# Second attention layer of a graph network: normalised rows turned first, x2 evacuated ahead of the small work

**Profile.** The page is one execution under the profiler, slowest core; times in us unless marked ns, Lnnn a source line. Parts: engine busy times, 40 slices in busy tenths (PEclk is TensorE's granted clock), DMA queues, the critical chain, the costliest instruction groups (busy, mean ns, idle before and its releaser), DMA issues. The chain is left out here.

```text
span 5070.1 us, 81958 instructions
## 1 busy us (share of the span) xinstructions
PE 3950.2 (78%) x17865; PEld 3048.2 (60%) x17865; DVE 3723.9 (73%) x13592; ACT 2798.4 (55%) x7488; POOL 2683.5 (53%) x3830
## 2 busy tenths in 40 slices
PE   7886477777777677777748888788789997998897
PEld 2464366666666555555526666666667774766665
DVE  7996599999999565555537776776679995766665
ACT  0253477777777444333325554555479994545444
POOL 0177455555555577777755555665310006777776
PEclk9998799999999766555557776886799997988988
DMA  1132677777777433333323222332146663333332
GB/s 29 34 96 71 146 239 232 234 233 227 232 230 237 129 113 112 112 112 112 112 82 93 85 85 78 88 86 80 46 164 217 216 214 119 91 97 100 101 103 76
DMA packets 486495, 666.73 MB, mean 132 GB/s; under 512 B 89971, under 2 KB 348437, under 8 KB 486266
## 3 DMA queue, kind: packets, MB, share of 16 engines
q1 hardware_dynamic: 392186, 435.25, 28.0%
q0 software_dynamic: 94080, 229.20, 15.6%
HBM read 330.39 MB, written 355.85 MB: 135 GB/s over the span
## 5 line engine op out<-in xcount | busy, mean ns | idle before, releaser
L1291 POOL DMA_INDIRECT dst_rows<-embed,gather_idx x392 | 394.3, 1006 | 187.0 <-issue 106.8
L1291 POOL DMA_INDIRECT src_rows<-embed,gather_idx x392 | 384.6, 981 | 119.4 <-issue 119.4
L1096 PE MATMUL ps_x<-w2c,e1T 128*128 128x256 f32 (+1 forms) x782 | 219.9, 421 | 252.9 <-DVE x L930 252.5
L1498 ACT COPY carry<-ps_a 32x136 f32<-32x136 f32 x392 | 103.5, 264 | 548.5 <-PE ps_a L1589 541.4
L1059 PE MATMUL ps_hth<-r,rw 128*128 128x256 f32 x1564 | 372.4, 389 | 0.6 <-ACT rw L992 0.6
L1306 POOL DMA_INDIRECT x_rows<-x_new,final_idx x196 | 196.2, 1001 | 325.2 <-DVE x_new L1459 277.2
L1797 PE MATMUL n_ps_z<-n_wsum,n_hT 128*128 128x256 f32 x1564 | 359.2, 379 | 0.3 <-DVE n_hT L1718 0.3
L1587 PE MATMUL ps_a<-vals,same_src 128*128 128x136 f32 x784 | 251.5, 417 | 129.7 <-DVE avg L1367 68.5
L1059 PEld LDWEIGHTS ps_hth<-r,rw 128*128 128x128 f32 x1564 | 308.9, 198 | 47.5 <-ACT rw L992 1.4
L1096 PEld LDWEIGHTS ps_x<-w2c,e1T 128*128 128x128 f32 (+1 forms) x782 | 149.3, 205 | 296.0 <-issue 274.5
L1628 PE MATMUL ps_kv<-qkv,cT 128*128 128x256 f32 x784 | 268.5, 504 | 71.7 <-DVE x_new L1472 63.5
(11 more groups left out here) (254 smaller groups left out, 12598.5 us busy)
## 6 DMA issues: line engine op xcount, KB each, us to landing
embed<-xt SPq DMA_DIRECT2D x260, 396.0 KB, 4.3
embed<-e SPq DMA_DIRECT2D x260, 198.0 KB, 4.5
x_rows<-x SPq DMA_DIRECT2D x130, 396.0 KB, 4.5
n_x_in<-x_rows SPq DMA_DIRECT2D x130, 396.0 KB, 3.3
xt<-in_x_dram SPq DMA_DIRECT2D x130, 384.0 KB, 3.7
out_dram<-n_o_sb SPq DMA_DIRECT2D x130, 384.0 KB, 2.3
keys<-sorted_key_rows SPq DMA_DIRECT2D x98, 256.0 KB, 3.4
krow<-key_rows SPq DMA_DIRECT2D x49, 256.0 KB, 3.2
```

What stands on the lines that cost most here:

```text
L1096: o = pe.matmul(ps_x[0:p, j, :], e1T[:, mg % 2, j, 0:p], c["w2c"][:, :], start=True, stop=True)
L1291: pool.indirect_dma_start(tile[:, slot, j, :], None, source[:, :], bass.IndirectOffsetOnAxis(idx[:, islot, kind, j:j + 1], 0)).then_inc(lo ...
L1498: nc.scalar.copy(carry[QUAD:, j, :], ps_a[QUAD:, j, 0:VW]).then_inc(carry_ready, 1)
```

**Starting point.**

| quantity | value |
|---|---|
| time, median of 3 runs | 5105.01 us (5088.5 to 5113.45) |
| the profiled execution's own time | 5071.82 us |
| its span | 5070.1 us |
| first and last copy to n2T (start), 49 copies | 2696.5 and 3676.4 us |
| TensorE busy over the span | 3950.2 us (78%) |
| VectorE busy over the span | 3723.9 us (73%) |
| ScalarE busy over the span | 2798.4 us (55%) |
| GpSimd busy over the span | 2683.5 us (53%) |

**Computes.**

```python
def gt_layer(edge_index, embeds, qT, kT, vT, ln_s, ln_b):        # D = 128, HEAD = 8, E = 25000 edges
    rows, cols = (edge_index[0], edge_index[1])
    rowE = embeds[rows]; colE = embeds[cols]
    q, k, v = (rowE @ qT), (colE @ kT), (colE @ vT)               # each reshaped to (-1, HEAD, hd)
    att = jnp.clip(jnp.einsum('ehd,ehd->eh', q, k), -10.0, 10.0)
    expAtt = jnp.exp(att)
    attNorm = jax.ops.segment_sum(expAtt, rows, num_segments=n)[rows]
    res = ((expAtt / (attNorm + 1e-08))[..., None] * v).reshape(-1, d)
    out = jax.ops.segment_sum(res, rows, num_segments=n) + embeds
    return layernorm(out) * ln_s + ln_b
...
embeds = x @ W_P_w + W_P_b + W_pos
embeds = gt_layer(..., q1, k1, v1, ln1_s, ln1_b)
embeds = gt_layer(..., q2, k2, v2, ln2_s, ln2_b)
x = x + embeds @ inv_w + inv_b              # called x2 in the kernel
h = jnp.maximum(_layernorm(x), 0.0)         # 50000 x 256
H = l2_normalize_rows(h); HtH = H.T @ H     # and a graph convolution with H after it
```

**Patch.** Only the second layer's order changes; no instruction is added or dropped, and the sizes stay. TensorE turns the normalised rows at the head of its step in place of behind the `ps_a`/`ps_hth` loop, then turns the destination rows, then the source rows (before: source, destination); the source rows now wait for `n2T` of the same step. VectorE copies `n2T` right behind `avg`, in place of behind `vals`. The x2 evacuation with its statistics moves ahead of the block that inverts the norms, fills the five small columns of x2 and scales `rw`.

```diff
@@ VectorE, step @@
                         den[:, 1, :, :].unsqueeze(3).to_broadcast([P, ET, HEADS, HD]), ALU.mult).then_inc(avg_ready, 1)
+                if last:
+                    g, mg = s - F, m - F
+                    if exists(g):
+                        need(dve, n2_turned, g + 1)
+                        need(dve, x2_mm, g)
+                        dve.tensor_copy(n2T[:, :, :], ps_r[:, :, :]).then_inc(n2T_ready, 1)
...
                         vals[:, a2, :, D:VW].unsqueeze(3).to_broadcast([P, ET, HEADS, HD]), ALU.mult).then_inc(vals_ready, 1)
-                if last:
-                    g, mg = s - F, m - F
-                    if exists(g):
-                        need(dve, n2_turned, g + 1)
-                        need(dve, x2_mm, g)
-                        dve.tensor_copy(n2T[:, :, :], ps_r[:, :, :]).then_inc(n2T_ready, 1)
...
                 else:
+                    g, mg = s - F, m - F
+                    if exists(g):
+                        need(dve, x2_mm, g + 1)
+                        need(dve, r_ready, g - 3)
+                        if not isinstance(g, int) or g >= 4:
+                            dve.wait_ge(new_stored[mg % 4], dma_count(g - 4, mg % 4, 4, 16 * ET))
+                        dve.tensor_tensor(x2[:, mg % 4, :, 0:W], ps_kv[:, :, :, :].rearrange("p j k d -> p j (k d)"),
+                                          rrow[:, mg % 8, :, EW:EW + W], ALU.add).then_inc(x2_ready, 1)
+                        need(dve, x2_ready, g + 1)
+                        tail = stats(x2[:, mg % 4, :, 0:W], 1, m, x2_stat, g)
+                    if exists(gd) or exists(g):
+                        tail.then_inc(mv_ready, 1)
 
                     g, mg = s - K, m - K
...
                         o.then_inc(rw_ready, 1)
-                    g, mg = s - F, m - F
...
-                        tail.then_inc(mv_ready, 1)
@@ TensorE, step @@
+                g, mg = s - F, m - F
+                if last and exists(g):
+                    need(pe, n_ready, g + 1)
+                    need(pe, rT_ready, g + F - B if not isinstance(s, int) else min(s - B, EG))
+                    for j in range(ET):
+                        o = pe.transpose(ps_r[:, j, :], nrmd[:, mg % 2, j, :], c["ident"][:, :])
+                    o.then_inc(n2_turned, 1)
                 g, mg = s - B, m - B
                 if exists(g):
-                    pe.wait_ge(r_loaded[mg % 8], dma_count(g, mg % 8, 8, 16 * ET))
-                    need(pe, rT_ready, g)
-                    if last:
-                        need(pe, n2T_ready, g - F + B)
-                    for j in range(ET):
-                        o = pe.transpose(ps_r[:, j, :], rrow[:, mg % 8, j, 0:D], c["ident"][:, :])
-                    o.then_inc(r_turned, 1)
                     pe.wait_ge(c_loaded[mg % 2], dma_count(g, mg % 2, 2, 16 * ET))
                     need(pe, cT_ready, g)
                     for j in range(ET):
                         o = pe.transpose(ps_c[:, j, :], crow[:, mg % 2, j, 0:D], c["ident"][:, :])
                     o.then_inc(c_turned, 1)
+                    pe.wait_ge(r_loaded[mg % 8], dma_count(g, mg % 8, 8, 16 * ET))
+                    need(pe, rT_ready, g)
+                    if last:
+                        need(pe, n2T_ready, g - F + B + 1)
+                    for j in range(ET):
+                        o = pe.transpose(ps_r[:, j, :], rrow[:, mg % 8, j, 0:D], c["ident"][:, :])
+                    o.then_inc(r_turned, 1)
...
                 g, mg = s - F, m - F
                 if last and exists(g):
-                    need(pe, n_ready, g + 1)
-                    need(pe, rT_ready, s if not isinstance(s, int) else min(s, EG))
-                    for j in range(ET):
-                        o = pe.transpose(ps_r[:, j, :], nrmd[:, mg % 2, j, :], c["ident"][:, :])
-                    o.then_inc(n2_turned, 1)
                     need(pe, n2T_ready, g + 1)
```

**Predicted.** The prediction took the loop of handovers between TensorE and VectorE to set the step: 0.52 us over 49 steps gives 25 us, or 38 us at low clock; taking about 30 us, it forecast 5075 us, range 5015 to 5125 us.

**After the run.** The kernel now needs 2.2% more time.

The changed kernel takes 5197.06 us (median of four runs, 5194.05 to 5201.1) where the kernel before took 5096.76 us in the same comparison (5076.88 to 5113.45): a ratio on record of 1.0217, 95% interval 1.0186 to 1.0249 (the two medians alone give 1.020). It is slower by about 100 us, or 2 us in each of the 49 steps.

A forecast was written before the change was run, and what follows sets the result against it.

The forecast's parts named there:

- TensorE's waits for n2T (0.78 us) and for the x2 evacuation (2.74 us) go: In each step of the changed stage, TensorE no longer stands 0.78 us for n2T and 2.74 us for x2's evacuation.
- a new wait appears ahead of the source rows: At the head of the step, source rows wait for n2T; the 2.74 us mostly move there and are not won.
- 0.52 us per step leave the path: Around the TensorE-VectorE loop, 1.96 and 0.55 us leave, x2 matmuls' 1.99 us enter; over 49 steps 25 us won.
- where the clock is low TensorE alone sets the step: In low-clock steps of the changed stage, only TensorE's 0.78 us wait for n2T goes, 38 us in all.
- about 30 us are won: Whole kernel: the gain taken, beside 25 us from the loop and 38 us if the clock were low throughout.
- the term for the clock: Changed stage: no clock effect entered the gain of about 30 us; a lower or higher clock was named only as possible.
- the way to the other side: Changed stage: idle time gathered ahead of the source rows lowers the clock, losing some 75 us; any slowdown over 0.5%: 0.18.
- a stretch at clock 0.70: Profile window with 303 matmuls in 100 us, the pace feared for most of the changed stage's 980 us.
- one at 0.83: Profile window with 439 matmuls in 130 us, the faster pace against which the 75 us loss was set.

**Why the prediction was wrong.**

The main cause of the measured outcome is TensorE's clock. The change makes TensorE wait 3.7 us for n2T straight ahead of the step's longest run of matmuls (the source-row turns, then the loop that for each of four tiles sums into `ps_a` and adds to HtH), and behind this gap nearly every loop runs at the low clock: 171 of 172 groups of four HtH matmuls took over 1.6 us, most of them 2.08 us, where the kernel before had 83 groups at about 1.13 us and 83 over 1.6 us. In the steps read, one tile of the loop takes 3.21 us at the low clock from one group to the next (3241.20 - 3237.99) and 1.72 us at the high clock (3206.49 - 3204.77), which is 6 us per step of four tiles. By this estimate the 88 further low groups cost 88 x 1.49 = 131 us, and the stretch of the second layer grew by 133 us in the trace, its granted clock falling from 0.76 to 0.68. When that gap was filled with ten matmuls without use, and nothing else was altered, the changed kernel took 0.9678 of the time of the kernel before in place of 1.0217, and 164 of 172 groups ran at 1.13 us.

What in the change makes the gap is the order on VectorE. Before, the small block of 2.4 us (norms, small columns, `rw`) stood ahead of the evacuation: with x2 at the low clock it ran while TensorE was still at x2, and TensorE waited at most 0.84 us ahead of k and v; with x2 at the high clock it held up k and v, by 2.6 to 2.75 us, and not the loop directly. Now it stands behind the evacuation, between x2 and the avg and n2T that TensorE's loop waits for, while VectorE idles for x2 (325.8 us over 49 steps, 6.6 us each) just ahead of it. With the evacuation moved ahead of the small block alone, the kernel took 1.0342 of the time before; with only that part of the change undone, it took 0.9833.

Point by point:

- That TensorE's waits for n2T (0.78 us) and for the x2 evacuation (2.74 us) go: right. The first is gone, the second is 23.4 / 42 = 0.6 us on average.
- That a new wait appears ahead of the source rows, and that most of the idle time moves there: right. It measures 154.1 us over 42 waits. What this wait would do to the matmuls behind it was not in the sum.
- That 0.52 us per step leave the path, 25 us in all: the sign was right at equal clocks, and the size was half of what was found. With the gaps of both kernels filled with matmuls without use, a step whose loop ran at the high clock took 17.2 us in the changed order and 18.2 us in the order before (medians), 1.0 us less.
- That where the clock is low TensorE alone sets the step, so that its 0.78 us wait is a pure gain: wrong. In one step at the low clock VectorE waited 7.31 us for TensorE's x2, and then TensorE 3.63 us for VectorE's n2T. The two took turns, because the small block came behind the wait that could have held it.
- That about 30 us are won: this is the step that failed. The sum counted the waits that leave and the new wait that comes, and kept the mix of clocks of the kernel before, as if the granted clock were given. The new wait put a gap ahead of the loop and so took the loops from 83 to 171 low groups of 172: the term for the clock, put at nothing in the sum, came to some 131 us by the estimate above (TensorE's busy time in the stretch grew by 93 us net), and the kernel became about 100 us slower.
- The clock was named as the way to the other side: 75 us above the forecast, 5150 us, with a chance of 0.18 for any slower outcome. The mechanism was that one; the time came 122 us above the forecast of 5075 us. The 75 us set a stretch at clock 0.70 (3.03 recorded matmuls per us) against one at 0.83, though the stage before averaged 0.76 and 3.14 per us, so that against this average 0.70 throughout would have cost only some 37 us. The changed stage fell below that stretch, to 0.68 and 2.77 matmuls per us, and to 0.65 with the evacuation moved alone.

The Trainium skill, "TensorE: Matmul & The Clock Gate", section "HAM oscillation — how this bites in real kernels", tells of a kernel that waits between bursts of matmuls and begins each burst at the low clock again. These traces agree in that the gap of 3.7 us recurs in every step and every loop behind it is low. They differ in that in 22 of 41 steps the four turns right behind the gap still took 0.63 us, and the clock fell only in the first group of the loop.

**What to carry to other kernels.**

Total idle time of TensorE says little; where it lies says more. A wait straight ahead of the longest run of matmuls can put nearly that whole run at the low clock, as it did here, so a reorder that gathers several small waits into one there can lose several times what it saves: read the durations of one recurring group of matmuls at both levels, and count how often each occurs, before pricing a move. Work that fills a wait of another engine should stay in that wait: here a block of 2.4 us, moved from ahead of VectorE's wait for x2 to behind it, became part of TensorE's wait. Matmuls without use in a gap are a cheap test of whether the clock or the chain is what costs, and here they were also a gain: the changed kernel went from 1.0217 to 0.9678 of the time of the kernel before, about 5%, and the kernel before to 0.9769.

**What the runs showed of the hardware that was not expected.**

The low clock outlasts its gap by far. In the changed kernel it covers the whole loop and most of the x2 matmuls behind it. Two rows of its timeline, the first and the last group of four HtH matmuls of one loop:

```profile
3212.74 2.08 PE L1603 MATMUL ps_hth<-r,rw 128*128 128x256 f32 x4
...
3222.36 2.08 PE L1603 MATMUL ps_hth<-r,rw 128*128 128x256 f32 x4
```

All groups of this loop, 11.7 us of matmuls nearly back to back, stay at 2.08 us, and the x2 matmuls behind them still take 3.46 us for the eight that take 1.89 us with the gap filled; only q is back at 1.05 us. With the gap filled, the same loop keeps to 1.13 us throughout. So matmuls alone did not bring the clock back within the loop once it was low; why not, these runs do not show.

The kernel before shows the other case, a gap that cost little. TensorE waited 2.74 us ahead of k and v:

```profile
3217.89 3.37 PE L1628 MATMUL ps_kv<-qkv,cT 128*128 128x256 f32 x8 [2.74 <-DVE x_new L1472]
...
3221.10 0.60 PE L1569 MATMUL ps_r<-ident,src_rows 128*128 128x128 f32 x4
...
3222.98 1.13 PE L1596 MATMUL ps_hth<-r,rw 128*128 128x256 f32 x4
```

Here k and v took 3.37 us in place of the 1.97 us of other steps, and the turns and the loop behind them were at the high clock again. Of the 20 steps of that kernel with a wait over 2.5 us there and a whole loop behind it, 11 had k and v at 3 us or more, and all 11 loops behind them ran high; in the other 9, k and v still took about 1.97 us, TensorE waited some 1.4 us more for avg, and 7 of the 9 loops ran low. So what a gap costs depends on which matmuls the low stretch falls on: in these steps some 1.4 us on k and v, some 6 us on a loop. What puts it on one or the other was not tried.

A gap need not be long, either: with the small block put back ahead of the evacuation the gap was 1.9 us in two steps that follow each other, and the loop behind it ran low in one and high in the other (2.07 and 1.13 us per group). What decides between them at an equal gap was not tried.
